# Earlier logarithms in the ramp of a hyperbolic attention, and more buffers for the top-1 experts

## The chip, the cores and the metric

The kernel runs on one core of a Trainium2 chip. The metric is the device time of one execution in microseconds (us). Before the change the median of three runs is 1241.43 us (1240.38 to 1244.52).

TensorE multiplies matrices, ScalarE evaluates functions, VectorE and GpSimd work element by element, and SyncE (SP) issues most of the DMA transfers. Each engine runs its own list of instructions in order, and semaphores order the lists among each other. The program's long-lived data lie in SBUF with 128 partitions, the results of the matmuls in PSUM.

## The reference

The program is a chain of six residual blocks over an input of 4 x 512 tokens with 128 channels: a gated long convolution, a cross attention, a grouped attention with a top-2 mixture of experts, a hyperbolic attention, a memory attention and a top-1 mixture of experts. The change touches two of them. The hyperbolic attention (16 heads of 8 channels, 512 tokens each) is

```python
q_norm_sq = jnp.sum(q * q, axis=-1, keepdims=True)
k_norm_sq = jnp.sum(k * k, axis=-1)[:, :, None, :]
qk = jnp.einsum('bhnd,bhmd->bhnm', q, k)
diff_sq = jnp.maximum(q_norm_sq + k_norm_sq - 2.0 * qk, 0.0)
denom = jnp.maximum((1.0 - q_norm_sq) * (1.0 - k_norm_sq), 1e-06)
cosh_arg = jnp.maximum(1.0 + 2.0 * diff_sq / denom, 1.0)
distance = jnp.where(cosh_arg > 1.0, jnp.arccosh(jnp.maximum(cosh_arg, 1.0 + 1e-12)), 0.0)
attn = jax.nn.softmax(-distance, axis=-1)
out = jnp.einsum('bhnm,bhmd->bhnd', attn, v)
```

and the last block gives each token to one of eight experts:

```python
one_hot = jax.nn.one_hot(jnp.argmax(xf @ Wg + bg, axis=-1), e)
h = jax.nn.gelu(jnp.einsum('td,edh->eth', xf, W1), approximate=True)
y = jnp.einsum('eth,ehd->etd', h, W2)
out = jnp.einsum('etd,te->td', y, one_hot)
```

## The kernel before

**Hyperbolic attention, its units.** The scores of four heads of one batch entry are a step: 16 steps (`STEPS`). A step has eight units (`UNITS`) of 128 keys by two heads by 512 queries, so one unit is a tile of 128 x 1024, and there are 128 units n. TensorE makes two products for a unit: `distances(n)` (the squared distance, from rows of split bf16 values, the norms' rows among them) and `reciprocals(n)` (the inverse of the denominator, from 20 side rows `SIDE`). VectorE makes two passes: `clipped(n)` takes the distance to `dpos` (line 2960), and `ratio(n - 1)` multiplies it with the inverse into the buffer `t` (line 2968). Four units are a quad. A step has two quads, form 0 and form 1, and `form_of(it, p)` says which pair p of units belongs to which: in step 0 the first four units are form 0, in all later steps the pairs alternate. ScalarE works on whole quads of 128 x 4096: two square roots (lines 2748, 2749), after which GpSimd adds them (line 2947, eight additions a quad), then a logarithm (2772), then an exponential (2777) whose result TensorE multiplies with the values (2691). From step 3 on form 0 goes another way: VectorE makes a product (`product`, line 2977), ScalarE takes one root of it (2742). `t` has six quads, `r` (the other root or the product) has three.

**Order.** It is written out by hand. VectorE and TensorE run over n with fixed offsets (values of a step at n = 23, 24, 27, 28 after its start, the output at 31). ScalarE does roots(0,0), roots(0,1), roots(1,0), a table load, logs(0,0), logs(0,1), weights(0,0), weights(0,1), roots(1,1), and then a step a turn: the roots of step it, a table load, and the logarithms and exponentials of step it - 1. GpSimd does the sums in the order of the quads.

**The preparation.** Ahead of the units the `hp` buffers hold the projections q and k, which are split into three bf16 parts each, their norms, and the inverses of 1 - norm, which are split too (`alpha`, `arest`, `aparts`; `apart` holds two rows of 0 or 1024). SP stores all of this to DRAM and loads it back in another layout. Part 0 is for steps 0 to 3, part 1 for the rest. `store_norms(part)` waits for the norms' parts, then for `apart`, then for `aparts`, and issues 11 stores; `load_splits(it)` has six loads, `load_norms(it)` four. Before step 0 SP stores the splits 0 and 1, then the norms of part 0, and then loads. Part 1 of the norms is finished while the first units run: VectorE makes the reciprocal and one product at n == 2 (`inverses(1)`, lines 3042 and 3047), GpSimd makes the differences (2931, 2934, 2937), ScalarE two copies (2832, 2836). The buffers `r` and `t` lie over the `hp` buffers; two paddings (`kept_r`, `kept_t`) keep the first quads free, and VectorE waits at n == UNITS + 1 and at n == 2 * UNITS + 1 for the stores that still read what it will write over.

**Top-1 experts.** The tokens are sorted into 23 tiles of 128 (`NT`). GpSimd gathers each tile with an indirect DMA into one of `XR` = 8 buffers `xt` (line 1548), and scatters the result from one of `YR` = 4 buffers `yo` (line 1555). It does eight loads first and then load(t + 8), store(t) in turn; load(t + 8) waits for the output of tile t, since the buffer also holds the residual. TensorE transposes the tile (1583), multiplies with the first weights (1591) and with the second (1606), VectorE adds the residual into `yo` (1689), and waits for the scatter four tiles ahead. SP loads 256 KB of weights a tile into four buffers (1536), and VectorE copies the second weights (1665).

## Time and profile before

| | |
|---|---|
| median of three runs | 1241.43 us (1240.38 to 1244.52) |
| the profiled execution | 1243.08 us, its span 1241.4 us |
| TensorE, matmul | 939.5 us busy, 76% |
| VectorE | 944.3 us, 76% |
| ScalarE | 789.6 us, 64% |
| GpSimd | 580.2 us, 47% |
| hyperbolic stage | about 586 to 1104 us of the span |
| top-1 experts | about 1171 us to the end |

The profile is of one execution. A busy share is a mean over all six blocks, which have different limits. Times in the views are microseconds from the start of the span; "idle before" is the time an engine stood before an instruction, and the arrow names what released it. A line of the timeline can hold several equal instructions in a row (x2, x8), and then its time is that of all.

### The profile page before, as it was taken

How to read it: one execution, taken by the hardware profiler on the slowest of the kernel's cores; microseconds unless marked ns; L12 is line 12 of the kernel's file. 1: busy time of each engine (PE TensorE's matmuls, PEld its weight loads, DVE VectorE, ACT ScalarE, POOL GpSimd, SP SyncE). 2: the span in 40 equal slices, each digit the busy share in tenths (PEclk: the TensorE clock that was granted, in tenths of full speed). 3: DMA queues.
4: the chain of work that ended last, by engine and by line, in shares of the span. 5: the costliest groups of instructions: out<-in, count | busy, mean ns of one | idle time of the engine just before them, and what ended most of it. 6: DMA issues, size and time to landing. Idle time of an engine off the chain costs nothing. (4 is left out here: it accounts for less than half of the span.)

```text
span 1241.4 us, 16769 instructions
## 1 busy us (share of the span) xinstructions
PE 939.5 (76%) x5214; PEld 467.4 (38%) x5214; DVE 944.3 (76%) x2056; ACT 789.6 (64%) x1028; POOL 580.2 (47%) x522
## 2 busy tenths in 40 slices
PE   5786963699999569991778766798889768358395
PEld 2544332455555459991301011121111112027295
DVE  5685769688887657775789879899999999846422
ACT  3402656266667334441647999999999999954242
POOL 0002200022222157751367698878888888411266
PEclk9897976689999769996855566655555666677599
DMA  7000000322110148762261000001100000021263
GB/s 192 18 1 1 1 1 1 118 63 72 39 39 17 50 147 237 241 198 85 76 188 38 26 25 26 26 27 41 34 25 26 26 25 1 0 68 43 86 187 90
DMA packets 63209, 80.72 MB, mean 65 GB/s; under 512 B 15173, under 2 KB 40188, under 8 KB 63121
## 3 DMA queue, kind: packets, MB, share of 16 engines
q1 hardware_dynamic: 54048, 67.33, 18.4%
q0 software_dynamic: 4336, 9.19, 2.6%
q10 hardware_dynamic: 4736, 3.15, 0.8%
q8 instruction: 42, 0.69, 0.2%
q14 instruction: 47, 0.38, 0.1%
HBM read 64.54 MB, written 15.34 MB: 64 GB/s over the span
## 5 line engine op out<-in xcount | busy, mean ns | idle before, releaser
L2947 POOL TENSOR_TENSOR hb_t<-hb_t,hb_r 128x512 f32<-128x512 f32 x248 | 357.4, 1480 | 76.8 <-ACT hb_r L2742 51.0
L2960 DVE TENSOR_SCALAR hb_dpos<-hb_psR 128x1024 f32<-128x1024 f32 x128 | 155.8, 1218 | 18.1 <-PE hb_psR L2667 11.9
L2691 PE MATMUL hb_psO<-hb_t,ha_va 128*9 128x512 f32 x512 | 109.8, 956 | 71.3 <-ACT hb_t L2777 64.9
L2968 DVE SCALAR_TENSOR_TENSOR hb_t<-hb_psR,hb_dpos 128x1024 f32<-128x1024 f32 x128 | 155.2, 1212 | 0.4 <-PE hb_psR L2676 0.4
L2676 PE MATMUL hb_psR<-ha_q,ha_k 20*128 20x512 bf16 x256 | 122.4, 576 | 33.6 <-DVE hb_dpos L2960 33.5
L2161 ACT ACTIVATE ga_att<-ga_psB 128x512 f32<-128x512 f32 (+3 forms) x256 | 101.1, 452 | 67.5 <-PE ga_psB L2025 46.2
L2667 PE MATMUL hb_psR<-ha_q,ha_k 78*128 78x512 bf16 x256 | 122.7, 580 | 9.8 <-DVE hb_t L2968 3.6
L2228 DVE TENSOR_REDUCE ga_nm<-ga_psA 128x1 f32<-128x128 f32 (+3 forms) x256 | 113.0, 485 | 15.9 <-PE ga_psA L2003 14.5
L2777 ACT ACTIVATE hb_t<-hb_t 128x4096 f32<-128x4096 f32 (+2 forms) x32 | 111.2, 3522 | 0.0
L1970 POOL TENSOR_SCALAR_AFFINE_SELECT ga_att<-ga_att 128x512 f32<-128x512 f32 x48 | 30.7, 639 | 135.1 <-ACT ga_att L2161 135.1
L2977 DVE SCALAR_TENSOR_TENSOR hb_r<-hb_t 128x1024 f32<-128x1024 f32 x52 | 84.2, 1619 | 2.8 <-POOL hb_t L2947 2.8
L1638 ACT ACTIVATE m2x_e_act_out<-m2x_e_psU,m2x_e_bias 128x128 f32<-128x128 f32 x156 | 44.6, 369 | 57.2 <-PE m2x_e_psU L1591 57.0
L2748 ACT ACTIVATE hb_r<-hb_t 128x4096 f32<-128x4096 f32 x19 | 68.5, 3605 | 12.0 <-DVE hb_t L2968 12.0
L2749 ACT ACTIVATE hb_t<-hb_t,ha_one 128x4096 f32<-128x4096 f32 x19 | 70.2, 3694 | 0.0
L2772 ACT ACTIVATE hb_t<-hb_t 128x4096 f32<-128x4096 f32 x19 | 68.2, 3604 | 0.0
L2667 PEld LDWEIGHTS hb_psR<-ha_q,ha_k 78*128 78x128 bf16 x256 | 19.4, 113 | 128.8 <-issue 65.4
L2025 PE MATMUL ga_psB<-ga_q,ga_k 75*128 75x512 bf16 (+2 forms) x192 | 62.6, 339 | 6.1 <-ACT ga_att L2161 5.9
L2676 PEld LDWEIGHTS hb_psR<-ha_q,ha_k 20*128 20x128 bf16 x256 | 15.7, 102 | 134.9 <-DVE hb_dpos L2960 112.8
L2002 PE MATMUL ga_psA<-ga_mask_bf,ga_ident_bf 128*128 128x128 bf16 x256 | 59.6, 234 | 8.7 <-PEq L943 7.7
L2003 PE MATMUL ga_psA<-ga_k,ga_q 72*128 72x128 bf16 x256 | 59.5, 234 | 0.0
L2000 PE MATMUL ga_psA<-ga_k,ga_q 72*128 72x128 bf16 (+2 forms) x192 | 56.7, 295 | 0.0
L1678 DVE SCALAR_TENSOR_TENSOR m2x_e_hT<-m2x_e_psG,m2x_e_bias,m2x_e_act_out 128x128 f32<-128x128 f32 x156 | 43.9, 343 | 15.0 <-PE m2x_e_psG L1597 13.3
(469 smaller groups left out, 2052.2 us busy)
## 6 DMA issues: line engine op xcount, KB each, us to landing
m2x_e_w<-in_L_ffn_W_dram SPq DMA_DIRECT2D x78, 256.0 KB
m1x_e_w<-in_L_ffn_W_dram SPq DMA_DIRECT2D x23, 256.0 KB, 4.0
ga_q<-qx SPq DMA_DIRECT2D x48, 96.0 KB
ha_q<-hqx SPq DMA_DIRECT2D x48, 96.0 KB
ha_k<-hkx SPq DMA_DIRECT2D x48, 96.0 KB
hy_fwd<-in_const_fwd_dram SPq DMA_DIRECT2D x1, 2048.0 KB
f_down<-in_L_ffn_W_dram ACTq DMA_DIRECT2D x4, 512.0 KB, 4.1
hsx<-hp_aparts SPq DMA_DIRECT2D x6, 288.0 KB
```

The costliest lines, as they stand in the source:

```text
L2161: act.activation(att[:, g % 2, c, i, P * c:SEQ], psB[:, m % 3, P * c:SEQ], ACT.Exp, scale=SCALE).then_inc(b_exp, 1)
L2228: dve.tensor_reduce(nm[:, g % 2, i, c:c + 1], psA[:, (16 * it + n) % 3, 0:P * c + P], AX.X, ALU.max, negate=True).then_inc(a_max, 1)
L2667: mm = pe.matmul(psR[:, dist_slot(n), i, :], k[0:ROWS, it % 2, i0 + i, P * c:P * c + P], q[0:ROWS, it % 2, i0 + i, :], start=True, stop=True)
L2676: mm = pe.matmul(psR[:, side_slot(n), i, :], k[SIDE:SIDE + SROWS, it % 2, i0 + i, P * c:P * c + P], q[SIDE:SIDE + SROWS, it % 2, i0 + i, : ...
L2691: mm = pe.matmul(psO[32 * i:32 * i + VW, :], va[:, CH * (it // G) + c, HPG * (it % G) + i, :], t[:, (2 * it + form) % T_QUADS, 2 * half + ...
L2748: act.activation(quad(r, it, form), quad(t, it, form), ACT.Sqrt)
L2749: act.activation(quad(t, it, form), quad(t, it, form), ACT.Sqrt, bias=one[:, 0:1]).then_inc(root_ready, 1)
L2777: act.activation(tt, tt, ACT.Exp, scale=-1.0 if by_product(it, form) else -2.0).then_inc(w_ready, 1)
L2947: half_sum = pool.tensor_tensor(tt, tt, rr, ALU.add)
L2960: dve.tensor_scalar(dpos[:, n % 2, :], psR[:, dist_slot(n), :, :].rearrange("p i t -> p (i t)"), 0.0, None, ALU.max).then_inc(dpos_ready, 1)
L2968: dve.scalar_tensor_tensor(out=unit(t, n), in0=psR[:, side_slot(n), :, :].rearrange("p i t -> p (i t)"), scalar=CAP, in1=dpos[:, n % 2, :] ...
L2977: dve.scalar_tensor_tensor(out=unit(r, n), in0=tt, scalar=1.0, in1=tt, op0=ALU.add, op1=ALU.mult).then_inc(m_ready, 1)
```

## The change

In the hyperbolic stage:

- `form_of` gives step 1 the quads of step 0: the first four units are form 0, the last four form 1.
- The inverses of part 1 are made later. `inverses(1)` moves from n == 2 to n == UNITS + 4, after the ratio of unit 11, and the three differences that GpSimd made are VectorE's now: one behind it, one at n == UNITS + 6, one at n == UNITS + 7. ScalarE's first copy comes after roots(1,0), the second after logs(0,0).
- The stores of the inverses are a function of their own (`store_inverses`), with three stores for q and one for k, which writes the three repeats in one transfer; part 1 of them is issued ahead of the loads of step 3. Before step 0 the splits are loaded ahead of the stores of the norms.
- The semaphore of the norm stores is split in two, `nx_stored` and `sx_stored`. SP waits for all stores at step 4 instead of step 2, VectorE waits for the `sx` stores at n == 2 * UNITS + 7. A padding puts `aparts` and `apart` further back.

In the top-1 experts `XR` goes from 8 to 12 and `YR` from 4 to 8.

```diff
-            XR, WR, YR, DR = 8 if direct else 6, 4, 4, 3
+            XR, WR, YR, DR = (12, 4, 8, 3) if direct else (6, 4, 4, 3)
...
+            ones_row = s.sb("ones_row", [1, SEQ], BF16)
+            s.sb("pad", [P, 1336])
             aparts = s.sb("aparts", [P, 3, 2, SEQ], BF16)
             apart = s.sb("apart", [P, 2, SEQ], BF16)
-            ones_row = s.sb("ones_row", [1, SEQ], BF16)
...
-                return (p // 2, p % 2) if it == 0 else (p % 2, p // 2)
+                return (p // 2, p % 2) if it <= 1 else (p % 2, p // 2)
...
+                    def store_inverses(part):
...
                         sp.wait_ge(alo_ready, part + 1)
+                        heads_of = q_rows.stop - q_rows.start
                         for a in range(3):
                             sp.dma_start(sx[0, steps, :, 0:18, :].rearrange("s i (x y z) t -> (s i) x y z t", x=3, y=3)[:, :, a, :, :].rearrange("p x z t -> p x (z t)"),
-                                         aparts[q_rows, :, :, :].rearrange("p x z t -> p x (z t)")).then_inc(norms_stored, 16)
-                            sp.dma_start(sx[1, steps, :, 6 * a:6 * a + 6, :].rearrange("s i r t -> (s i) r t"),
-                                         aparts[k_rows, :, :, :].rearrange("p a s t -> p (a s) t")).then_inc(norms_stored, 16)
+                                         aparts[q_rows, :, :, :].rearrange("p x z t -> p x (z t)")).then_inc(sx_stored, 16)
+                        sp.dma_start(sx[1, steps, :, 0:18, :].rearrange("s i (a r) t -> (s i) a (r t)", a=3),
+                                     aparts[k_rows, :, :, :].rearrange("p (b a) s t -> p b (a s t)", b=1).to_broadcast([heads_of, 3, 6 * SEQ])).then_inc(sx_stored, 16)
...
-                    store_norms(0)
                     sp.wait_ge(first_stored, 96)
                     load_splits(0)
-                    sp.wait_ge(norms_stored, 16 * NORM_STORES)
+                    store_norms(0)
+                    store_inverses(0)
+                    sp.wait_ge(nx_stored, 16 * NX_STORES)
+                    sp.wait_ge(sx_stored, 16 * SX_STORES)
                     load_norms(0)
...
-                    sp.wait_ge(parts_stored, 48 * (SPLITS - 2))
-                    sp.wait_ge(norms_stored, 32 * NORM_STORES)
                     for it in range(2, STEPS):
+                        if it == 3:
+                            store_inverses(1)
+                        if it == G:
+                            sp.wait_ge(parts_stored, 48 * (SPLITS - 2))
+                            sp.wait_ge(nx_stored, 32 * NX_STORES)
+                            sp.wait_ge(sx_stored, 32 * SX_STORES)
                         sp.wait_ge(side, UNITS * (it - 1))
...
-                        inverse_high(1)
-                        inverse_middle(1)

                     prepare()
                     roots(0, 0)
                     roots(0, 1)
                     roots(1, 0)
+                    inverse_high(1)
                     act.preload_act_table_set("natural_log_exp_and_others")
                     logs(0, 0)
+                    inverse_middle(1)
                     logs(0, 1)
...
+                    pool.wait_ge(sx_stored, 16 * SX_STORES)
                     pool.tensor_scalar(apart[:, 0, :], norm[:, :], 1.0, 1024.0, ALU.is_ge, ALU.mult).then_inc(apart_ready, 1)
                     pool.tensor_scalar(apart[:, 1, :], norm[:, :], 1.0, 1024.0, ALU.is_lt, ALU.mult).then_inc(apart_ready, 1)
...
-                    pool.tensor_tensor(alpha[:, 1, :], gap[:, :], alpha[:, 0, :], ALU.subtract).then_inc(alpha_ready, 1)
...
-                    pool.tensor_tensor(arest[:, :, :], alpha[:, :, :], aparts[:, 0, :, :], ALU.subtract).then_inc(arest_ready, 1)
...
-                    pool.tensor_tensor(aparts[:, 2, :, :], arest[:, :, :], aparts[:, 1, :, :], ALU.subtract).then_inc(alo_ready, 1)
...
-                        if n == 2:
-                            inverses(1)
...
                         if n == 2 * UNITS + 1:
-                            dve.wait_ge(norms_stored, 32 * NORM_STORES)
+                            dve.wait_ge(nlo_ready, 2)
+                            dve.wait_ge(apart_ready, 4)
+                            dve.wait_ge(nx_stored, 32 * NX_STORES)
+                        if n == 2 * UNITS + 7:
+                            dve.wait_ge(sx_stored, 32 * SX_STORES)
...
+                        if n == UNITS + 4:
+                            inverses(1)
+                            other_inverse(1)
+                        if n == UNITS + 6:
+                            inverse_rest(1)
+                        if n == UNITS + 7:
+                            inverse_low(1)
```

## Rows read from the trace of the kernel before

**Rows 1.** Busy time by stretch: us, then PE, PEld, DVE, ACT, POOL, clock, DMA.

```profile
663.00:1092.00 429.00, 326.48 (x1026) 55.76 (x1030) 388.41 (x335) 428.15 (x143) 340.04 (x234) 0.56 0.08 24
```

**Rows 2.** Timeline of ScalarE in the ramp: start, us, instruction, idle before.

```profile
662.99 3.62 ACT L2748 ACTIVATE hb_r<-hb_t 128x4096 f32<-128x4096 f32 x1 [7.58 <-DVE hb_t L2968]
...
671.51 7.12 ACT L2772 ACTIVATE hb_t<-hb_t 128x4096 f32<-128x4096 f32 x2
...
686.96 3.62 ACT L2748 ACTIVATE hb_r<-hb_t 128x4096 f32<-128x4096 f32 x1
...
694.09 3.60 ACT L2748 ACTIVATE hb_r<-hb_t 128x4096 f32<-128x4096 f32 x1
...
725.15 3.62 ACT L2742 ACTIVATE hb_r<-hb_r 128x4096 f32<-128x4096 f32 x1
```

**Rows 3.** Timeline of VectorE in the ramp.

```profile
625.54 1.22 DVE L2968 SCALAR_TENSOR_TENSOR hb_t<-hb_psR,hb_dpos 128x1024 f32<-128x1024 f32 x1
626.67 3.34 DVE L3042 RECIPROCAL hp_gap<-hp_gap 128x512 f32<-128x512 f32 x1
...
630.66 1.22 DVE L2960 TENSOR_SCALAR hb_dpos<-hb_psR 128x1024 f32<-128x1024 f32 x1
...
656.81 1.22 DVE L2968 SCALAR_TENSOR_TENSOR hb_t<-hb_psR,hb_dpos 128x1024 f32<-128x1024 f32 x1
...
665.52 1.22 DVE L2960 TENSOR_SCALAR hb_dpos<-hb_psR 128x1024 f32<-128x1024 f32 x1
...
681.47 1.22 DVE L2968 SCALAR_TENSOR_TENSOR hb_t<-hb_psR,hb_dpos 128x1024 f32<-128x1024 f32 x1
...
696.87 2.21 DVE L2977 SCALAR_TENSOR_TENSOR hb_r<-hb_t 128x1024 f32<-128x1024 f32 x1 [2.83 <-POOL hb_t L2947]
...
714.31 1.26 DVE L2977 SCALAR_TENSOR_TENSOR hb_r<-hb_t 128x1024 f32<-128x1024 f32 x1
723.37 0.26 DVE L3002 RECIPROCAL hb_rs<-hb_psT 128x16 f32<-128x16 f32 x1 [7.80 <-PE hb_psT L2703]
```

**Rows 4.** Timeline around the first unit: SP, TensorE, GpSimd, ScalarE.

```profile
612.81 0.42 SPq L2535 DMA_DIRECT2D hsx<-hp_aparts  x1
...
617.88 0.45 SPq L2549 DMA_DIRECT2D ha_q<-hnx  x1
...
618.81 2.27 POOL L2901 TENSOR_TENSOR hp_parts<-hp_rest,hp_parts 128x512 bf16<-128x512 f32 x2 [1.92 <-ACT hp_parts L2814]
...
622.12 1.86 PE L2667 MATMUL hb_psR<-ha_q,ha_k 78*128 78x512 bf16 x4 [3.24 <-DMA ha_k<-hsx]
...
632.19 1.06 ACT L2832 ACTIVATE hp_aparts<-hp_alpha 128x1024 bf16<-128x1024 f32 x1 [7.62 <-POOL hp_alpha L2931]
```

**Rows 5.** Timeline of SP: the last stores of part 1, the next load.

```profile
638.77 0.32 SPq L2533 DMA_DIRECT2D hsx<-hp_aparts  x1
...
642.90 1.28 SPq L2535 DMA_DIRECT2D hsx<-hp_aparts  x1
647.40 0.67 SPq L2542 DMA_DIRECT2D ha_q<-hqx  x1
```

**Rows 6.** VectorE's product, line 2977: ns min/median/max, first and last start.

```profile
L2977 DVE SCALAR_TENSOR_TENSOR hb_r<-hb_t x52: 1215/1302/2206, 696.9 to 1052.6; 128x1024 f32<-128x1024 f32 x52
```

**Rows 7.** Top-1 experts: timeline of GpSimd and VectorE, and line 1665.

```profile
1180.83 0.95 POOL L1548 DMA_INDIRECT m1x_e_xt<-m1x_tokens,m1x_source  x1 [0.30 <-issue]
1186.24 0.95 POOL L1548 DMA_INDIRECT m1x_e_xt<-m1x_tokens,m1x_source  x1 [4.46 <-DVE m1x_e_yo L1689]
...
1234.89 0.98 POOL L1555 DMA_INDIRECT out_dram<-m1x_e_yo,m1x_target  x1 [0.31 <-issue]
...
1185.19 0.29 DVE L1689 TENSOR_TENSOR m1x_e_yo<-m1x_e_psY,m1x_e_xt 128x128 f32<-128x128 f32 x1 [10.05 <-PE m1x_e_psY L1606]
...
1188.98 0.29 DVE L1689 TENSOR_TENSOR m1x_e_yo<-m1x_e_psY,m1x_e_xt 128x128 f32<-128x128 f32 x1 [0.71 <-PE m1x_e_psY L1606]
...
L1665 DVE COPY m1x_e_wd<-m_down x23: 426/428/586, 1172.0 to 1229.4; 128x512 f32 x23
```

More of the change, by code:

```diff
@@ L2525, in store_norms @@
                         for j, rows in ((0, q_rows), (1, k_rows)):
-                            sp.dma_start(nx[j, steps, :, :, :].rearrange("s i r t -> (s i) r t"), nparts[rows, :, :]).then_inc(norms_stored, 16)
+                            sp.dma_start(nx[j, steps, :, :, :].rearrange("s i r t -> (s i) r t"), nparts[rows, :, :]).then_inc(nx_stored, 16)
                         sp.wait_ge(apart_ready, 2 * part + 2)
                         for n in range(2):
-                            sp.dma_start(sx[0, steps, :, SROWS - 1 - n, :].rearrange("s i t -> (s i) t"), apart[q_rows, n, :]).then_inc(norms_stored, 16)
@@ L2530, in store_norms @@
-                        sp.dma_start(sx[1, steps, :, SROWS - 2:SROWS, :].rearrange("s i r t -> (s i) r t"), apart[k_rows, :, :]).then_inc(norms_stored, 16)
+                            sp.dma_start(sx[0, steps, :, SROWS - 1 - n, :].rearrange("s i t -> (s i) t"), apart[q_rows, n, :]).then_inc(sx_stored, 16)
+                        sp.dma_start(sx[1, steps, :, SROWS - 2:SROWS, :].rearrange("s i r t -> (s i) r t"), apart[k_rows, :, :]).then_inc(sx_stored, 16)
+                    def store_inverses(part):
+                        steps = (slice(0, G), slice(G, STEPS))[part]
+                        lines = (slice(0, HEADS), slice(HEADS, BATCH * HEADS))[part]
+                        q_rows = lines
+                        k_rows = slice(64 + lines.start, 64 + lines.stop)
@@ L2831, in inverse_high @@
                         act.wait_ge(alpha_ready, 2 * part + 2)
+                        if part == 1:
+                            act.wait_ge(sx_stored, 16 * SX_STORES)
                         act.activation(aparts[:, 0, :, :], alpha[:, :, :], ACT.Copy).then_inc(ahi_ready, 1)
```

35 lines of the change are left out of this document (18 added, 17 removed).

## The prediction, before the changed kernel ran

> **What bounds the kernel now.** I read the busy time by stretch first. From 663 to 1092 us of the span ScalarE is busy 428.15 of 429.00 us, VectorE 388.41 and the matmuls 326.48 [rows 1]: for a third of the span the hyperbolic stage is a queue of ScalarE work without a hole. Its end can only move if this queue starts earlier or gets shorter. So I read ScalarE's timeline around its start [rows 2]. The last hole is 7.58 us long and ends at 662.99 with the square roots of step 1, form 0 (released by VectorE's ratio); behind it stand a table load, two logarithms (from 671.51), two exponentials, a table load and the roots of step 1, form 1 (686.96 to 694.09), with no hole. The question is therefore when VectorE gives the first roots of step 1, what is put into ScalarE's queue after it, and whether VectorE can still feed a queue that starts earlier.
>
> In the expert stage at the end I read GpSimd, because it issues every gather and scatter. It has one hole: eight gathers end at 1181.78, the ninth starts at 1186.24 behind the first output, and from there to 1235.87 it issues 15 gathers and 23 scatters back to back, the last start at 1234.89 [rows 7]. 38 issues in 49.63 us are 1.306 us each, of which 1 us is busy.
>
> **Ramp, first unit.** Before, the first distances wait until 622.12, for 3.24 us, on the last load of the stored side rows; these loads were issued from 617.88, behind the six loads of the head splits, which were issued after the last of eleven stores (612.81) [rows 4]. Now the splits are loaded ahead of the norm stores (from about 603.5, six issues, 4.6 us), two k stores fall away (2 x 0.46), so the last store issues at about 612.0 to 612.4. SP then waits for landing. The nearest row for that is the later set: last store issued at 642.90 + 1.28, next load at 647.40, so 3.2 us [rows 5]; a third of those bytes go here, so 2 to 3.2 us. Loads of the side rows from 614.4 to 615.6, against 617.88: 2.3 to 3.5 us earlier, the distances at 618.6 to 619.8. Then VectorE is late on something else: its wait for all low parts, which GpSimd ends at 618.81 + 2.27 = 621.08 [rows 4]. First clip at 621.2 instead of 623.27 (622.12 plus two products): 2.1 us earlier. Bounds: 0 (landing slow) and 2.2.
>
> **Ramp, reciprocal taken out of unit 2.** After the ratio at 625.54 the reciprocal starts at 626.67 (3.34 us) and the next clip only at 630.66 [rows 3]: 3.99 us go. GpSimd loses three operations there and ScalarE two copies; both were ahead of their need, so that counts nothing. VectorE is now 6.1 us ahead at each unit up to unit 11.
>
> **Ramp, quads.** In step 1 form 0 is now units 8 to 11 instead of 8, 9, 12, 13. The ratio of unit 11 starts at 656.81 and ends 1.22 later [rows 3]; with 6.1 us off: 651.95. ScalarE has finished the roots of step 0, form 1 by then (before at 655.4, the hole's start; now 649.3). So the roots of step 1, form 0 start at 652.0 instead of 662.99: **11.0 us earlier**.
>
> **Late inverses, on ScalarE.** Two copies now stand inside the queue that has no hole: one after these roots, one between the two logarithms. Each took 1.06 us [rows 4], about 0.97 from start to start: +1.95. From the roots to the first logarithm were 671.51 - 662.99 = 8.52 us, of which the roots 7.2; now the roots end at 659.2, the copy at 660.2, and the logarithm starts at 661.5. It takes 3.5 (half of 7.12), so the second copy runs from 665.0 to 666.1. From the first logarithm to the roots of step 1, form 1 were 686.96 - 671.51 = 15.45 us, now 16.4: they start at **677.9** instead of 686.96. That is 9.0 us.
>
> **Late inverses, on VectorE.** They are now in its stream at units 12, 14 and 15. Unit pitch is 2.466 us ((681.47 - 656.81)/10, ratio to ratio [rows 3]). Unit 12: the reciprocal with the product behind it is the 3.99 us from above, plus the difference that GpSimd did before (about 0.6): to 656.6. Units 13 and 14 to 661.5; rest 1.2 us (its input, the first copy, is there at 660.2); unit 15; the low part then needs the second copy, 666.1, while VectorE is there at about 664.8. This wait is real: behind it in VectorE's queue is the clip of unit 16, and behind that all of step 2. With 1.15 for the low part the clip of unit 16 starts at 667.3, against 665.52 before [rows 3]: 1.8 us **later**, while ScalarE is 9 earlier. The trace has no such operation beside GpSimd's sums, which now run through this stretch (about 649 to 670). The nearest row is the product of two SBUF operands beside the same sums: 1215 ns at least, 1302 median, 2206 at most [rows 6]. So each of the four costs 0 to 1.0 us more, I take 0.4. The wait for the second copy covers that of the first three; only the last counts: unit 16 at 667.3 to 667.7, up to 669.8 if all four take the most.
>
> What is late next: the roots of step 2, form 0 need the ratio of unit 21 (before 681.47 + 1.22), now 684.5 to 684.9. ScalarE is free for them at 694.09 - 9.0 = 685.1 [rows 2]. Cover 0.2 to 0.6 us: tight, but both ends hang on the same copy, so it doesn't move with the start. Next, the product of unit 24 waited for GpSimd until 696.87 (2.83 us) [rows 3]; that sum comes after the roots that are now 9 us earlier, so the wait goes and the product starts at 694.04 + 2.2 = 696.2. From there VectorE is 0.7 ahead: the last product of form 0, before 714.31 + 1.26, now ends at 714.9; ScalarE wants it at 725.15 - 9.0 = 716.1 [rows 2]. Then VectorE waited 7.8 us for the output of step 0 (723.37), which hangs on ScalarE's exponential; with that 9.0 earlier it is due at 714.4, so this wait shrinks to nothing. So VectorE's two long waits, 10.6 us, pay for its lag (2.2) plus ScalarE's lead (9.0), and just fit. Afterwards a cycle repeats in which VectorE has room: of its 40.6 idle us in [rows 1] some 12.4 lie in the ramp (these waits and 1.7 for TensorE), and 28 spread over the 13 steps that follow, 2 us a step. I take **8.8 us** for the ramp (9.0 less 0.2 for the tight place); bounds 5.5 (all four operations at their most, and no gain at the first unit) and 9.2.
>
> **Stores and waits that move.** SP stores the inverses of part 1 after the loads of step 2 and before those of step 3, from 667.5. By the rows the six earlier ones needed 638.77 to 647.40, 8.6 us [rows 5], so they land by 676.5 and the loads of step 3 by about 680. VectorE waits for them at unit 23 (about 684.6), TensorE needs the loads at unit 24 (687): 6 to 8 us of cover, and the cost is nothing. The pad and the new order of buffers issue nothing. The values product of step 1 now needs form 1 only at its third turn; the ratio of unit 34 gets a wait behind it, which by the order before would have ended 0.7 us ahead.
>
> **Top-1 experts.** With 12 input buffers four more gathers fill the hole: 1.253 each, to about 1186.8; the thirteenth needs the first output (1185.19 + 0.29 [rows 7]), which is there. 34 issues are left at 1.306 us: the end at 1187.1 + 44.4 = 1231.5 against 1235.87, **4.3 us**. Could TensorE be late instead? Outputs come 1.895 us apart where nothing holds them ((1188.98 - 1185.19)/2 [rows 7]); with 8 output buffers no store holds them, so the 23rd comes at 1185.2 + 22 x 1.895 = 1226.9, 3 us before its scatter. GpSimd stays the bound. The eight output buffers gain nothing by themselves, but remove the holds that would have carried TensorE past 1231. Bounds: 2 (the fill loads get slower beside the weights) and 4.5.
>
> The rows show issues of 0.95 us in the hole-free start and 0.98 at the end, with or without copies beside them [rows 7]. The Trainium skill, SBUF — State Buffer, section "SBUF: two separate sides", speaks against the part: a float32 copy of VectorE within SBUF locks GpSimd out of writing descriptors. VectorE's copies (428 ns [rows 7]) come closer together when TensorE runs freely; by that rule each could hold one issue, and two in the filled stretch would take 0.9 of the 4.3 us. The last issues, with no copy beside them, have the same pitch, so the trace doesn't bear it out.
>
> **Sum.** 8.8 + 4.3 = 13.1 us. The stages between shift rigidly. The profiled execution took 1243.1 us (span 1241.4 and 1.7 around it): 1230.0 by that. The median shown is 1241.4, 1.65 below it, so the forecast is **1228.3 us**.
>
> **Rivals.** (a) VectorE becomes the bound in the ramp: the four moved operations collide with the sums at their worst, or the unit-15 wait is longer. For: cover of 0.2 us. Against: it fits by count. Each us beyond comes off; about 3 lost: 1231.3. Chance 0.14. (b) The last stage gives nothing, since TensorE at its lower clock or the gathers' landing sets it: 1232.6. Against it the pace of 1.895. Chance 0.08. (c) The first unit isn't earlier, as the landing takes 5 us: 2.1 lost, 1230.4. Chance 0.05. (d) Slower: the k inverses are stored by one broadcast DMA instead of three. If that one isn't spread over the 16 DMA engines, it lands late. Six stores moved 1.73 MB in 8.6 us, 200 GB/s, 12.5 per engine; 295 KB in part 0 would take 23 us, 885 KB in part 1 70 us. The first unit then starts near 639 (16 later than before) and VectorE stands at unit 23 for another 35: 1241 - 13 + 18 + 35 = 1281. It decides from 20 us of delay over both. Against it: its outer dimension is 16 and 48 heads, as in the stores before. Chance 0.03. (e) The queue of ScalarE doesn't start earlier because a wait I don't see holds it: no change, 1240. Chance 0.02. The forecast keeps 0.68.
>
> **Numbers.** Range 1226.3 to 1233.6: lower end 9.2 + 4.5 and 1.4 for the clock's and the runs' spread, upper end past (a) to (c). About 0.3% (3.7 us) is what can be told from no change. Faster: the forecast, (a), (b), (c): 0.95. Same 0.02, slower 0.03.
>
> **What would show it.** First clip near 621.2; next clip after the first ratio without a reciprocal; roots of step 1 at 652.0 and 678.0; a short VectorE wait on the second copy before unit 16; no wait on GpSimd before the first product; ScalarE without a hole from 652; GpSimd without a hole from 1172 less 8.8. Wrong if ScalarE shows holes between 678 and 716, if VectorE stands before unit 23, or if GpSimd waits for outputs.

## The result, and the profile after

The changed kernel took 1233.01 us (median of 20 executions, 1229.46 to 1246.79) against 1241.59 us (20 executions, 1239.47 to 1245.32). The ratio is 0.9942, 95% interval 0.9923 to 0.9961. It is faster, by 0.6%, where 1.06% was forecast. The 20 executions fall into two groups: 16 from 1229.46 to 1234.21, and 4 at 1241.59, 1242.34, 1246.46 and 1246.79. The 16 have a median of 1232.1, so without the four the gain would be 9.5 us instead of 8.6. The profiled execution is one of the four (1246.46, span 1244.7). A second set of the changed kernel (experiment 1) has no such execution; its profile (span 1231.2) shows the other case.

Up to 690 us these two profiles of the changed kernel are alike, but for a shift of 0.7 us from the stages ahead. ScalarE's timeline in the profiled execution after (start, us, instruction, idle before in brackets); it answers to [rows 2], and the hyperbolic stage here starts 1.4 us later than in the profile of before:

```profile
653.36 3.62 ACT L2763 ACTIVATE hb_r<-hb_t 128x4096 f32<-128x4096 f32 x1 [2.66 <-DVE hb_t L2977]
...
660.48 1.04 ACT L2849 ACTIVATE hp_aparts<-hp_alpha 128x1024 bf16<-128x1024 f32 x1
...
662.83 3.62 ACT L2787 ACTIVATE hb_t<-hb_t 128x4096 f32<-128x4096 f32 x1
666.35 1.04 ACT L2853 ACTIVATE hp_aparts<-hp_arest 128x1024 bf16<-128x1024 f32 x1
...
679.23 3.62 ACT L2763 ACTIVATE hb_r<-hb_t 128x4096 f32<-128x4096 f32 x1
...
687.20 3.62 ACT L2763 ACTIVATE hb_r<-hb_t 128x4096 f32<-128x4096 f32 x1 [0.76 <-DVE hb_t L2977]
...
716.99 1.28 ACT L2757 ACT_TABLE_LOAD   x1
732.70 3.62 ACT L2757 ACTIVATE hb_r<-hb_r 128x4096 f32<-128x4096 f32 x1 [14.43 <-DVE hb_r L2986]
```

Less the 1.4 us, the roots of step 1 start at 652.0 and 677.9: the forecast's numbers. The last line is what was not forecast: the roots of step 3 stand 14.43 us behind VectorE's product. VectorE there:

```profile
697.31 1.22 DVE L2977 SCALAR_TENSOR_TENSOR hb_t<-hb_psR,hb_dpos 128x1024 f32<-128x1024 f32 x1
...
698.44 18.71 DVE L2986 SCALAR_TENSOR_TENSOR hb_r<-hb_t 128x1024 f32<-128x1024 f32 x1
...
717.08 1.21 DVE L2969 TENSOR_SCALAR hb_dpos<-hb_psR 128x1024 f32<-128x1024 f32 x1
```

One instruction of 1024 columns is 18.71 us long. The other 51 products of this profile take at most 2.25 us. GpSimd beside it, first and last stretch (the bracket is the wait before the first sum):

```profile
686.52 14.83 POOL L2956 TENSOR_TENSOR hb_t<-hb_t,hb_r 128x512 f32<-128x512 f32 x12 [13.18 <-ACT hb_t L2764]
...
713.54 2.52 POOL L2956 TENSOR_TENSOR hb_t<-hb_t,hb_r 128x512 f32<-128x512 f32 x2
```

From 686.52 to 716.06 GpSimd runs 24 sums without a break, one each 1.23 us; twelve of them in the first 14.83 us. The product came during the tenth, 0.46 us before its end, and ended at 717.15, 1.09 us after the last of the 24. So at each of the 14 handovers from the tenth sum to the last GpSimd went on and the product did not get in. I call this the lock-out below. In the profile of experiment 1 the same product comes at the same place and the same phase:

```profile
685.82 15.81 POOL L2956 TENSOR_TENSOR hb_t<-hb_t,hb_r 128x512 f32<-128x512 f32 x12 [13.18 <-ACT hb_t L2764]
...
697.73 1.53 DVE L2986 SCALAR_TENSOR_TENSOR hb_r<-hb_t 128x1024 f32<-128x1024 f32 x1
...
717.59 3.62 ACT L2757 ACTIVATE hb_r<-hb_r 128x4096 f32<-128x4096 f32 x1
```

It takes 1.53 us: the rest of the tenth sum and its own 1.08 us. Now it is GpSimd that is held: the twelve sums take 15.81 us instead of 14.83, one of them being 1 us longer. The roots of step 3 have no hole ahead of them.

The time from stage to stage shows where the rest lies (us between landmarks; a "first" or "roots" is a start, an exponential and a scatter are taken at their end):

| stretch | before | after, locked out | after, experiment 1 | forecast of the difference |
|---|---|---|---|---|
| first remainder to first clip | 28.9 | 26.6 | 26.5 | -2.1 |
| to roots of step 1, form 0 | 39.7 | 31.0 | 31.0 | -8.9 |
| to the table load ahead of the roots of step 1, form 1 | 22.7 | 24.6 | 24.6 | +1.9 |
| roots of step 1, form 1, to roots of step 3 | 38.2 | 53.5 | 39.1 | +0.2 |
| step 3 to last exponential | 367.6 | 367.6 | 367.6 | 0 |
| to the last copy | 7.8 | 8.0 | 8.2 | 0 |
| memory stage to first gather | 65.9 | 66.1 | 67.4 | 0 |
| first gather to last scatter | 64.0 | 59.4 | 59.4 | -4.3 |

The experts behave as forecast. GpSimd in the profile after, which answers to [rows 7]: thirteen gathers 1.25 us apart, then scatters and gathers to the end:

```profile
1179.81 1.09 POOL L1548 DMA_INDIRECT m1x_e_xt<-m1x_tokens,m1x_source  x1 [4.54 <-POOLq L1347]
...
1194.96 0.94 POOL L1548 DMA_INDIRECT m1x_e_xt<-m1x_tokens,m1x_source  x1 [0.30 <-DVE m1x_e_yo L1689]
1196.21 1.03 POOL L1555 DMA_INDIRECT out_dram<-m1x_e_yo,m1x_target  x1 [0.30 <-issue]
...
1238.21 0.98 POOL L1555 DMA_INDIRECT out_dram<-m1x_e_yo,m1x_target  x1 [0.31 <-issue]
```

### The profile page after: what moved, and what is told of

It is laid out like the page before. It is cut to its first block and busy times, and to the rows that moved or that the text cites. A ratio compares the mean times of both kernels' runs of the same rounds, so it can differ in the third digit from the quotient of the medians.

```text
span 1244.7 us, 16766 instructions
## 1 busy us (share of the span) xinstructions
PE 933.8 (75%) x5214; PEld 467.6 (38%) x5214; DVE 967.6 (78%) x2059; ACT 788.6 (63%) x1028; POOL 574.5 (46%) x519
## 5 line engine op out<-in xcount | busy, mean ns | idle before, releaser
L2691 PE MATMUL hb_psR<-ha_q,ha_k 20*128 20x512 bf16 x256 | 119.5, 563 | 58.3 <-DVE hb_dpos L2969 58.3
L2161 ACT ACTIVATE ga_att<-ga_psB 128x512 f32<-128x512 f32 (+3 forms) x256 | 101.1, 453 | 67.4 <-PE ga_psB L2025 46.2
L2682 PE MATMUL hb_psR<-ha_q,ha_k 78*128 78x512 bf16 x256 | 119.9, 567 | 10.1 <-DVE hb_t L2977 5.2
L2986 DVE SCALAR_TENSOR_TENSOR hb_r<-hb_t 128x1024 f32<-128x1024 f32 x52 | 101.8, 1958 | 0.0
L2757 ACT ACTIVATE hb_r<-hb_r 128x4096 f32<-128x4096 f32 x13 | 47.0, 3617 | 14.6 <-DVE hb_r L2986 14.4
```

The source lines that it names most:

```text
L2161: act.activation(att[:, g % 2, c, i, P * c:SEQ], psB[:, m % 3, P * c:SEQ], ACT.Exp, scale=SCALE).then_inc(b_exp, 1)
L2682: mm = pe.matmul(psR[:, dist_slot(n), i, :], k[0:ROWS, it % 2, i0 + i, P * c:P * c + P], q[0:ROWS, it % 2, i0 + i, :], start=True, stop=True)
L2691: mm = pe.matmul(psR[:, side_slot(n), i, :], k[SIDE:SIDE + SROWS, it % 2, i0 + i, P * c:P * c + P], q[SIDE:SIDE + SROWS, it % 2, i0 + i, : ...
L2986: dve.scalar_tensor_tensor(out=unit(r, n), in0=tt, scalar=1.0, in1=tt, op0=ALU.add, op1=ALU.mult).then_inc(m_ready, 1)
```

## Experiments

The kernel before ran beside each set; its medians were 1239.95 to 1242.76. Counts of "how many sums" in the expectations are rough; those in the results count the sum that the product meets, the first of an unbroken chain being 1. A chain counts as broken where GpSimd stands, and also where an earlier operation of VectorE got in and held a sum; that sum is then number 1. This second kind matters: by GpSimd's own pauses alone, 26 of the 52 products of before meet the 11th to the 16th sum, each behind a product that had got in, and none takes over 2.21 us.

**1 to 4: repeat, parts alone, and broken chains.** Experiment 1 is the changed kernel again. 2 has the ramp alone, 3 the experts' buffers alone:

```
-            XR, WR, YR, DR = (12, 4, 8, 3) if direct else (6, 4, 4, 3)    # 2: (8, 4, 4, 3)
```

4 is the changed kernel with GpSimd waiting, on its own semaphore, for each sum before it starts the next (a self-wait):

```
+                                    if it + form + k + i > 0:
+                                        pool.wait_ge(sum_ready, 2 * (QUAD * (2 * it + form) + k) + i)
                                     tt = t[:, (2 * it + form) % T_QUADS, k, SEQ * i:SEQ * i + SEQ]
```

> The changed kernel once more, unaltered, for a second profile and the spread of its times. Theory A (a product of VectorE, which reads two SBUF operands, is locked out by GpSimd's unbroken chain of sums in some executions): most executions near 1229 to 1234 us, some at 1241 to 1247; in a profile near 1230 the first product (unit 24) takes 1.2 to 2.3 us and ScalarE has at most 1 us of holes after 652; in one above 1240 a product takes over 10 us and ScalarE stands over 10 us before the root of step 3. Theory B (VectorE is simply too full in the ramp, the slow executions come from elsewhere, as the clock): ScalarE's holes between 678 and 720 are alike, 2 to 5 us, in every profile and no product is longer than 2.3 us.

> The hyperbolic part of the change alone; the experts' buffers stay at 8 and 4. Theory A: about 8.5 us faster than before in an execution without a lock-out, none or slower in one with it, so a median 5 to 9 faster and the same wide spread as the changed kernel. Theory B: 5 us faster with the spread of before (some 5 us).

> The experts' buffers of the change alone (12 and 8), the hyperbolic part as before. Both theories: 4.3 to 4.6 us faster (GpSimd's hole of 4.5 us filled), spread as before. If the loss against the forecast sat here it would be 1 to 2 us.

> The changed kernel, and GpSimd waits before each of its sums for the sum before it, so that its chain has a small gap after each (some 0.1 us, 16 a step, against 4 us of idle a step). Theory A: VectorE gets in at the next gap, no product over 2.3 us, no execution above 1236, median 1228 to 1230. Theory B: no change in median or spread against the changed kernel, or 1 to 2 us slower, as the sums come later.

Measured: 1 at 1231.35 us (ratio 0.9908, 0.9894 to 0.9922), 2 at 1234.04 (0.9934, 0.9917 to 0.9950), 3 at 1237.69 (0.9961, 0.9949 to 0.9973), 4 at 1231.07 (0.9912, 0.9899 to 0.9925). The ramp alone brings 8.7 us by the medians and the experts 5.1; together, without a lock-out, 11.4. That this is 2.4 less than the two parts added up lies within the intervals. With broken chains the hole of 0.75 us ahead of step 2 is gone, and the 52 products together take 76.0 us instead of 89.3. None of 1, 2 and 4 had an execution over 1240, so they don't decide on the lock-out.

**5: does the phase make it?** A kernel of its own, with short chains:

```
for i in range(12): pool.tensor_tensor(t[:, i, :], t[:, i, :], r[:, :], ALU.add).then_inc(sums, 1)
...
dve.wait_ge(sums, 12 * j + 3)
dve.tensor_scalar(c[:, 0:d], flat[:, 0:d], 0.0, None, ALU.max)      # d grows from chain to chain
dve.scalar_tensor_tensor(out=b[:, :], in0=a[:, :], scalar=1.0, in1=a[:, :], op0=ALU.add, op1=ALU.mult)
```

> A measurement by itself: all stages are left out and the output is only x. 192 chains of 12 GpSimd sums (128x512, in place, as in the hyperbolic stage), and into each chain VectorE sends one operation of 1024 columns behind a filler of growing length, so that its start scans one pitch of the sums (1.225 us): 96 products of two SBUF operands in steps of about 13 ns, 24 operations with one SBUF operand, 24 with one operand in PSUM, and 48 products with GpSimd waiting for its own sum before the next. Theory A (an unbroken chain can lock the product out for its rest): most of the 96 take 1.2 to 2.4 us, but at least one, and perhaps a handful near one phase (0.45 us before the running sum's end), lasts until the chain ends, 5 to 11 us; none of the 48 with gaps is over 2.4 us, nor are those with one SBUF operand or with PSUM. Theory B (VectorE was merely full in the ramp, the long product of the one profile was something else): nothing over 2.4 us in any of the 192.

By line (count; ns min/median/max; first and last start): two SBUF operands (96 products beside unbroken chains and 48 with self-waits), then one, then one in PSUM.

```profile
L3551 DVE SCALAR_TENSOR_TENSOR z_b<-z_a x144: 1214/1766/2355, 10.4 to 3061.0; 128x1024 f32<-128x1024 f32 x144
L3553 DVE TENSOR_SCALAR z_b<-z_a x24: 683/1212/1599, 1533.7 to 1887.3; 128x1024 f32<-128x1024 f32 x24
L3555 DVE SCALAR_TENSOR_TENSOR z_b<-z_ps,z_a x24: 1212/1214/1217, 1901.6 to 2245.4; 128x1024 f32<-128x1024 f32 x24
```

No lock-out; the expectation of theory A fell. What the scan gives is the normal price: the product takes 1.08 us plus what is left of the running sum, to within 0.01 us, but never under 1.21; the one product that came in the last 0.05 us took 2.36. The operation with one SBUF operand waits too (0.55 us plus the rest), that with a PSUM operand never.

**6: a finer phase, with traffic.** The same with ScalarE roots, a load and a ratio ahead of the product.

> A measurement by itself again: all stages are left out and the output is only x. 500 chains of 12 GpSimd sums as before, each now with three ScalarE square roots of 4096 columns and a load of 256 KB beside it, and VectorE's product of two SBUF operands follows a ratio that reads PSUM, as in the hyperbolic stage. 180 products scan 180 ns around the phase of the locked-out product (0.45 us before the running sum's end) one column (1.04 ns) at a time, 320 scan about 1 us in steps of three columns. Theory A: the lock-out needs the stage's other traffic or a phase narrower than the 13 ns steps of the first scan; then at least one product, most likely in the fine part, lasts until the chain's end (7 to 9 us), and the total of the three rounds varies by some us. Theory C, formed after the first scan (a product only ever waits for the running sum): all 500 take between 1.2 and 2.4 us and the rounds agree within 1 us; then phase, ScalarE and loads don't make the lock-out, and what lets it happen in the kernel stays open.

```profile
L3576 DVE SCALAR_TENSOR_TENSOR z_b<-z_a x500: 1242/1600/2242, 12.2 to 8069.8; 128x1024 f32<-128x1024 f32 x167
```

500 products, the longest 2.24 us; the four totals agree within 0.2 us. At the 5th sum no phase makes it, and neither do ScalarE and a load beside it. In both measurements the product met the 4th or 5th sum of a chain; in the kernel it meets the 10th. Counted in the profiles: before, each of the 52 products meets at most the 7th sum of an unbroken chain (the first one the 3rd, after a wait of 2.83 us for the first two, [rows 3]); in the changed kernel that of unit 24 meets the 10th, and no other one meets more than the 7th.

**7: long chains.** Chains of 28 sums; the product comes later:

```
for i in range(28): pool.tensor_tensor(t[:, q, k, :], t[:, q, k, :], r[:, q % 2, k, :], ALU.add).then_inc(sums, 1)
...
for i in range(5): clip, ratio          # ahead of the product
```

> A measurement by itself: all stages are left out and the output is only x. 300 chains of 28 unbroken GpSimd sums whose tiles walk through two rings as in the hyperbolic stage (before, the added tile was always the same), with ScalarE roots, float32 products of TensorE, loads and VectorE's clips and ratios beside them; the product of two SBUF operands meets the chain at its 10th or 11th sum instead of its 5th, its start scanning the pitch in steps of 4 ns. Reason for it: in the profile with the lock-out the sums before the product grew from 1.276 to 1.311 us at an unchanged pitch of 1.225 (each overlaps the next by 0.09), and no sum of the first two measurements was over 1.28. Theory A': a long unbroken chain lets this overlap grow, and a product that meets it then may be passed over; expected here are sums of 1.30 and more in some chains, and 1 to 20 of 300 products that last until the chain's end (15 us or more), which moves the total between rounds by tens of us. Theory C: every product waits for the running sum alone, at most 2.4 us, the rounds agree within 2 us.

```profile
L3558 POOL TENSOR_TENSOR z_t<-z_t,z_r 128x512 f32<-128x512 f32 x8400 | 10439.5, 1288 | 4803.5 <-DVE z_c L3602 4803.4
L3598 DVE SCALAR_TENSOR_TENSOR z_b<-z_a 128x1024 f32<-128x1024 f32 x300 | 4594.1, 15314 | 0.0
```

(Groups: busy us, mean ns.) The product's mean is 15.3 us: 206 of 300 last until their chain's end, 20.4 to 22.1 us, and the others 2.4 us at most. The product met the 11th to the 13th sum. The lock-out is reproduced, far more often than expected, and at any phase: in each stretch of 0.15 us of the running sum it caught 59 to 89% of the products. Of the 35 products that met a sum of 1.302 us or longer 34 were locked out, of the other 265 it was 172 (65%), so the sum's length matters less than I had thought.

**8: which factor?** The same, one factor changed in each stretch of 40 chains.

> A measurement by itself: all stages are left out and the output is only x. Twelve segments of 40 chains of 28 sums, the start of the product scanning the whole pitch in each; one factor of the third measurement is changed in each segment. There, 206 of 300 products were passed over until the chain's end. Theory A' (the length of the unbroken chain ahead of the product): as before (meets the 10th to 12th sum) about 27 of 40 locked out; meeting the 3rd or 4th sum, or the 5th to 7th: 0 to 3 of 40; meeting about the 17th: 27 or more; one self-wait per eight sums or per sum: 0 of 40 (over 3 us); one SBUF operand: some if a copy takes the same path, it is open. Theory D (the other engines' traffic makes it, since the first two measurements lacked TensorE and the walk through the rings): without TensorE, without ScalarE, without loads or with one fixed added tile one of the segments drops to 0 while meeting the 3rd sum stays near 27 of 40. Which of the traffic matters is left to the run.

The product's line, stretch by stretch (the numbers are the smallest, the median and the largest duration): as in 7; meeting the 4th or 5th sum; the 6th or 7th; the 17th or 18th; with one self-wait per eight sums:

```profile
L3609 DVE SCALAR_TENSOR_TENSOR z_b<-z_a x40: 1214/21183/22121, 34.9 to 1985.5; 128x1024 f32<-128x1024 f32 x40
...
L3609 DVE SCALAR_TENSOR_TENSOR z_b<-z_a x40: 1214/1770/2161, 2013.1 to 3487.5; 128x1024 f32<-128x1024 f32 x40
L3609 DVE SCALAR_TENSOR_TENSOR z_b<-z_a x40: 1234/1841/2250, 3527.3 to 4999.8; 128x1024 f32<-128x1024 f32 x40
L3609 DVE SCALAR_TENSOR_TENSOR z_b<-z_a x40: 13550/14388/14966, 5051.5 to 6983.6; 128x1024 f32<-128x1024 f32 x40
...
L3609 DVE SCALAR_TENSOR_TENSOR z_b<-z_a x40: 1214/1770/2358, 16400.8 to 17856.4; 128x1024 f32<-128x1024 f32 x40
```

Locked out are 25 of 40, none (at most 2.16 us), none (2.25), all 40 (at least 13.55), none (2.36). With a self-wait ahead of every sum: none of 40. So the length of the chain is needed, and Theory D, by which traffic alone makes it, falls. But the traffic has a large share at this length: against the 25 of 40 stand, without TensorE 29, without loads 29, with one fixed added tile 24, without ScalarE 14, with GpSimd and VectorE alone 2. An operation with one SBUF operand is locked out as well (28 of 40).

**9: how steep?** Four more lengths or operands of 60 chains, and sums of half the columns.

> A measurement by itself: all stages are left out and the output is only x. Six segments of 60 chains with all traffic. The fourth measurement gave by the sum that the product meets: 3rd to 6th 0 of 80 locked out, 10th to 12th 25 of 40, 16th to 17th 40 of 40. Theory A' (the chance grows with the number of unbroken sums ahead): meeting the 7th to 8th 0 to 5 of 60; the 9th or 10th 5 to 25 of 60 (the kernel's own product at the 10th: 4 of 29 executions); the 13th or 14th 50 or more. An operation with one operand in PSUM that meets the 17th: 0 of 60. Sums of half the columns: if it is the number of instructions that counts, a product meeting about the 11th half sum is locked out in some 20 of 60 and one meeting about the 20th in all 60; if it is the time or the data moved, 0 of 60 and some 35 of 60.

```profile
L3609 DVE SCALAR_TENSOR_TENSOR z_b<-z_ps,z_a x60: 1212/1215/1216, 8227.1 to 10375.3; 128x1024 f32<-128x1024 f32 x60
```

With a PSUM operand nothing is locked out at the 17th sum, as this line shows (its largest is 1.216 us). With 7, 8 and 9, all traffic and two SBUF operands, locked out by the sum that was met: 4th to 7th 0 of 80, 8th 2 of 49, 9th 3 of 13, 10th 11 of 50, 11th 23 of 41, 12th 194 of 281, 13th 28 of 37, 14th and 15th 47 of 49, 17th and 18th 40 of 40. Half sums, 0.73 us long: 10th and 11th 1 of 49, 12th 5 of 11, 20th to 22nd 60 of 60. Half sums have a pitch of 0.685 us, so the 12th runs after 7.5 us of chain, which is six whole ones, where none was locked out. The time in the chain alone isn't it. Nor is the count alone, since a half sum counts less than a whole one (at the 10th and 11th 1 of 49 against 34 of 91). What it is that adds up stays open.

**10 and 11: the same in the kernel.** If the length decides, the kernel can be made to fall into it each time. In both, the first two products of step 3 come four units later; 11 also has one self-wait per quad:

```
+                        if n == PLAIN * UNITS + 6:
+                            product(PLAIN * UNITS)
+                            product(PLAIN * UNITS + 1)
...
+                            if it + form > 0:                                     # 11 only
+                                pool.wait_ge(sum_ready, 2 * QUAD * (2 * it + form))
```

> The changed kernel, but the first two products of step 3 (units 24 and 25) are issued four units later on VectorE, ahead of the product of unit 28, so that the first of them meets GpSimd's unbroken chain of 24 sums at about its 17th sum instead of its 10th. Nothing waits for these two alone, as ScalarE needs all four. Theory A': the lock-out comes in every execution, until the chain ends (about 715.5 us of the span, 9 to 10 us of waiting); the roots of step 3 start at about 722 instead of 717.5, and the time is 1236 to 1243 in all executions. Rival (the order alone costs, or the lock-out is chance at that one place): 1231 to 1233 usually, 1240 and more in at most 1 of 6.

> The same order of products, with one self-wait of GpSimd for each quad of eight sums. Theory A': no product over 2.4 us, and the time that of the changed kernel with these self-waits, 1230.6 us, in all executions. If the new order costs by itself, the time lies above it by the same amount as in the kernel without self-waits.

VectorE in 10, then in 11, at the three products (here x3 joins those of units 24, 25 and 28):

```profile
710.25 9.68 DVE L2986 SCALAR_TENSOR_TENSOR hb_r<-hb_t 128x1024 f32<-128x1024 f32 x3
```

```profile
705.12 5.87 DVE L2988 SCALAR_TENSOR_TENSOR hb_r<-hb_t 128x1024 f32<-128x1024 f32 x3
```

In 10 the first of them met the 19th sum and took 7.41 us, to the chain's end, and the roots of step 3 waited 4.63 us for VectorE. 10 took 1234.89 us (1233.41 to 1237.87, 6 executions; ratio 0.9954, 0.9939 to 0.9970), 11 took 1231.63 (1228.46 to 1232.92, 6 executions; 0.9926, 0.9910 to 0.9941). The two sets don't overlap. Both have the same order of products, so the order is not the difference; by itself it costs 1.0 us or so (11 against 15 below, from another set). The cost of the lock-out is 3.3 us instead of the 5 to 12 expected, and four of the six executions lie below the 1236 to 1243 that were forecast, because the product came later (at the 19th sum) and the chain had only 6 us left. One profile shows the lock-out; that the other five executions had it too is read from their times.

**12 and 13: two steps undone.** 12 puts the reciprocal back into unit 2, 13 puts step 1 back in pairs.

```
+                        if n == 2:
+                            inverses(1)                    # 12, out of n == UNITS + 4
-                return (p // 2, p % 2) if it <= 1 else (p % 2, p // 2)
+                return (p // 2, p % 2) if it == 0 else (p % 2, p // 2)      # 13
```

> The changed kernel with one move undone: the reciprocal of the late inverses (and the masked copy behind it) goes back into unit 2 of VectorE; all else stays. By the sum's steps the roots of step 1, form 0 start 3.99 us later than in the changed kernel (656.6 against 652.6 in its repeated run), those of form 1 as well, and the end moves by as much: 1231.4 + 4.0 = 1235.3 us; the reciprocal no longer stands in unit 12, where it wasn't on the path, so nothing comes back. Theory A and B both expect this, but B also expects the hole at the roots of step 2 (0.75 us) to go, since VectorE is less full in units 12 to 16: 1234.6. If the reciprocal in unit 12 was what made the ramp tight, the loss is under 3 us.

> The changed kernel with step 1 in pairs again (form 0 is units 8, 9, 12, 13) and all else as changed. By the steps the roots of step 1, form 0 then wait for the ratio of unit 13 instead of 11: two unit pitches (4.93) and the reciprocal with its product and difference, which now stand ahead of that ratio (4.4): 9.3 us later, and the end by as much, 1240.7 us. So quads alone, or late inverses alone, give little, and together 9. Rival: ScalarE's queue regains a part behind the start, as the roots of form 1 then need only two units more: under 6 us lost, 1237.

12: 1236.66 us (ratio 0.9962, 0.9949 to 0.9976), 5.3 above experiment 1 where 4.0 was expected (the two come from different sets); from the first clip to the roots of step 1 it needs 35.2 us instead of 31.0. The hole at the roots of step 2 shrinks from 0.75 us to 0.30, with one long operation less ahead of it on VectorE. 13: 1241.76 us (1239.45 to 1253.00, 12 executions; ratio 1.0023, 0.9998 to 1.0049); those roots come after 41.5 us instead of 31.0. So the quads carry the ramp: with pairs and late inverses nothing is left. Three of the 12 executions of 13 are at 1252.5 to 1253.0, 11 us above the rest; its product of unit 24 meets the 9th sum. Only their times say that these were lock-outs, as no profile caught one; of the four slow executions of the first set one was profiled, and three are put down to it by their times in the same way.

**14 to 16: the cure, and the rate.** 14 is experiment 4 with the self-waits left out in the last two steps; 15 has one self-wait per quad (the second hunk of 10 and 11 alone); 16 is the changed kernel a third time.

> The changed kernel with GpSimd waiting for its own sum before the next one in all but the last two steps. Theory A: no execution over 1235 (the changed kernel had 4 of 20 over 1241), no hole at the roots of step 2 (0.75 in the repeated runs of the changed kernel), and the tail behind the last exponential back at 8.2 us instead of 9.0: 1230.2 us. Theory B: the gaps do nothing, 1231.4, and slow executions come as often as before (in 1 of 5).

> The changed kernel with one self-wait of GpSimd for each quad of eight sums, instead of one ahead of every sum. The product of unit 24 then meets the second sum behind a break instead of the tenth of an unbroken chain. Theory A': no execution over 1236, the time that of the changed kernel's fast runs, 1231.2 us or up to 0.5 less. Theory B or a lock-out that doesn't depend on the chain's length: slow executions (over 1240) in 1 of 5.

> The changed kernel once more, unaltered, for how often it falls into the lock-out. By its 25 executions so far (4 over 1241): 1231.5 us as the usual time, and about 1 of 6 executions between 1240 and 1247; if none, the rate is nearer 1 in 8.

14: 1230.49 us (1229.96 to 1230.77, 5 executions; ratio 0.9917, 0.9905 to 0.9930). 15: 1230.64 (1228.70 to 1232.42, 5; 0.9904, 0.9888 to 0.9920). 16: 1231.05 (1230.18 to 1232.81, 4; 0.9908, 0.9893 to 0.9923). Without self-waits (after, 1, 2, 12, 13, 16; 10 apart, which was built to fall into it) 7 of 53 executions are some 10 to 15 us over the others of their kernel; with them (4, 11, 14, 15) none of 22. This alone is weak evidence: if the 7 had fallen on the 75 executions by lot, the 22 would have had none in 1 of 13 cases. What carries the cure are experiments 8 (0 of 40 against 25 of 40) and 10 against 11. 14 and 15 beat the kernel before by 0.8 to 1.0%. They match the changed kernel's undisturbed executions rather than beat them; what they take away is the slow group. From the end of the last exponential to the last copy it is 9.0 us in 4, 8.2 in 1, and 7.1 in 14 and 15, where 8.2 was expected of 14.

## Why the prediction was wrong

**Right.** First unit 2.1 us: 2.3. The reciprocal and the quads, 8.9 us from the first clip to the roots: 8.7. The two ScalarE copies 1.95: 1.9. VectorE's wait for the output of step 0 shrinks and the stage's rest is rigid: 367.6 us in every kernel. The stores spread over the engines (rival d fell). Top-1 experts 4.3: 4.6 by the profile.

**The step that failed** is the price of VectorE's operations beside GpSimd's sums. For the moved ones it is "each of the four costs 0 to 1.0 us more, I take 0.4", bounded by the largest of 52 products before, 2206 ns [rows 6]; the product of unit 24 was given no price of its own at all. The bound was read from a kernel in which every product meets at most the 7th sum of a chain. The same text moved GpSimd's sums 9 us ahead of the product ("the wait goes and the product starts at 694.04 + 2.2 = 696.2") and booked this as a gain alone. It didn't ask what the product would then meet. That wait on the first sum was what put the product at the chain's start. The other end of the bound, now measured, is the rest of the unbroken chain: 17.6 us in the profile, some 20 in experiment 7. In the kernel it came in 4 of the 29 executions of the unaltered changed kernel (one seen in the profile, three by their times). (By experiment 9 it is 11 of 50 at the 10th sum.) With VectorE's slack behind it, 14.4 of the 18.7 us arrive at ScalarE.

The Trainium skill, page "SBUF — State Buffer", section "SBUF: two separate sides", says that an operation of VectorE with two SBUF inputs and one of GpSimd that reads SBUF lock each other out, whichever starts first holding the ports "for the whole instruction". The normal case agrees: 1.08 us plus the rest of one sum. In the lock-out the measurement goes beyond one instruction, to the 15 sums from the tenth to the last, and there the measurement decides. The forecast had used the same section for another place, the experts' gathers, where next to nothing was lost: the gathers of the fill are 1.25 us apart, and in the profile of experiment 1 the two that meet a copy of VectorE last 0.08 us longer (1.03 us instead of 0.95).

**Mis-sized terms.** Without a lock-out the gain is 9.5 us (the 16 executions of the first set), 10.2 (the two profiles) or 11.4 (the medians of 1 and 16), against 13.1 forecast. In the profiles four terms are short, by 3.3 us together, against 0.5 that the first unit and the experts gave more. The stages ahead of the ramp, which the change does not touch, ended 0.7 us later in the profile of experiment 1 than in that of before. At the roots of step 2 a cover of 0.2 to 0.6 us was forecast; it is a hole of 0.75. The low part of the inverses, priced 1.15 plus 0.4, takes 2.32, since it meets a sum at its start. The wait for the second copy ahead of it, which was to cover the cost of the other three, is not there: the copy ends at 667.39, and VectorE comes only then, the first three having used up the cover (the first of them, priced at 0.6, took 1.64):

```profile
663.82 1.26 DVE L3065 TENSOR_TENSOR hp_arest<-hp_alpha,hp_aparts 128x1024 f32<-128x1024 f32 x1
...
667.42 2.32 DVE L3070 TENSOR_TENSOR hp_aparts<-hp_arest,hp_aparts 128x1024 bf16<-128x1024 f32 x1
```

With broken chains the hole closes (4, 14, 15), so its cause is the same contention in its mild form. The tail behind the last exponential is 0.4 longer. And "The stages between shift rigidly" failed by 1.5 us in the memory stage. The stretch from 24 to 44 us after its start in the profile of before, then in that of experiment 1 (us, busy PE, PEld, VectorE, ScalarE, GpSimd, granted clock, DMA share, GB/s):

```profile
1130.00:1150.00 20.00, 15.47 (x101) 13.30 (x101) 15.37 (x93) 8.82 (x22) 1.36 (x6) 0.75 0.18 53
```

```profile
1122.70:1142.70 20.00, 16.17 (x98) 14.07 (x97) 14.82 (x89) 8.48 (x22) 1.36 (x6) 0.68 0.18 53
```

TensorE is granted 0.68 of its 2.4 GHz in the mean instead of 0.75. The nine profiles with the new ramp and no lock-out show 0.64 to 0.69 there, experiment 3 and the two locked-out profiles (after, 10) 0.75 or 0.76. But 10 needs 67.2 us for the stage all the same, so the clock of this stretch isn't the whole of it. What lowers the clock stays open, and with it most of this term. It isn't the absolute time of the stage: experiment 13 starts it at 1108.2 us with 0.69, experiment 3 at 1107.5 with 0.75.

**The chances.** Rival (a), VectorE as the bound in the ramp, came nearest: it named the moved operations that collide with the sums "at their worst", but its worst was 3 us. Nothing pointed to executions slower than before; (d), the one slower rival, had another mechanism. Four of 20 executions lie some 10 to 15 us above the rest, but a median moves little by them: the lock-out accounts for 0.9 us of the 4.5 by which the gain of 8.6 stays behind 13.1, and the mis-sized terms for the rest. That the result still lies inside the range, near its edge, is no credit to the forecast: a median hides a lock-out that comes in one of five executions.

## What to carry to other kernels

Where GpSimd runs many tensor instructions back to back, an SBUF-to-SBUF operation of VectorE that comes late in the run can be held until the run ends. Count the instructions since GpSimd last paused or VectorE last got in. For float32 additions of 128 x 512 with the other engines busy, meeting the 7th or an earlier one cost that instruction's rest (0 of 80 locked out), the 10th was a lock-out in 11 of 50, the 17th or 18th in 40 of 40. A self-wait of GpSimd every eight instructions removed it for nothing that these runs could measure. And when a change removes a wait, ask what the wait had kept apart; a maximum read from the old profile bounds only the arrivals that the old order allowed.

## What the runs showed of the hardware

- The lock-out itself: 18.71 us for an instruction of 1.21 us, and up to 26.7 in experiment 9 (chains of 28 whole sums). Its chance grows with the number of unbroken GpSimd instructions, a half-size one counting less. The phase alone makes none: 596 products in experiments 5 and 6 scan it at the 4th and 5th sum, without one.
- The other engines' traffic changes how often it comes: at the 11th to 13th sum 25 of 40 with all, 14 without ScalarE, 2 with GpSimd and VectorE alone. Why isn't known.
- An operation with one SBUF operand waits and is locked out as one with two; one operand in PSUM frees it (1.217 us at most in 84 cases).
